# The prologue of a cross-attention and feed-forward kernel in another order: K projected and stacked ahead of the mixing of Q's weights

## The chip, the core and the metric

One core of one Trainium2 chip. The time is device microseconds of one execution. Engines are called as in the profile: PE is TensorE's matmuls and PEld its weight loads, DVE is VectorE, ACT is ScalarE, POOL is GpSimd, SP is SyncE, which here only issues transfers. All tensors are in f32.

## What is computed

Eight sequences of 128 tokens and 512 features. `x` is normalised and gives the queries, `ctx` gives keys and values. Each head's features come in groups of four, and a small 4x4 matrix per head mixes each group of q, k and v. After attention and its output projection a gated feed-forward layer with 1376 hidden units follows. Cut to what matters:

```python
def proj(x, W, bias):
    y = (x @ W.T + bias).reshape(b, s, H, dk, M)          # H=16, dk=8, M=4
    return jnp.transpose(y, (0, 2, 1, 3, 4))
def interfere(x):
    return x + 0.1 * amp[0] * jnp.einsum('bhsdi,hij->bhsdj', x, interference)
qh, kh, vh = interfere(proj(q, Wq, bq)), interfere(proj(k, Wk, bk)), interfere(proj(v, Wv, bv))
scores = jnp.einsum('bhqdm,bhkdm->bhqkm', qh, kh) / math.sqrt(dk)
out = jnp.einsum('bhqkm,bhkdm->bhqdm', jax.nn.softmax(scores, axis=3), vh)
...
x = x + attention(layernorm(x), ctx, ctx) @ Wo.T + bo
x = x + (silu(xn @ Wg.T) * (xn @ Wu.T)) @ Wd.T            # xn = layernorm(x)
```

## The kernel before

The mixing is linear in the features, so it is folded into the weights once, in the prologue. `BD` (128 x 4 x 128) holds, for each block of 128 features, a block diagonal matrix with 4x4 blocks: the identity plus 0.1 times the factor `amp` times a head's matrix. VectorE makes it from `mixs` (the matrices, by one small transfer on ScalarE's queue) and `amps` (the factor, by another one, L578): L699 scales the factor, L703 makes the 4x4 blocks, L707 spreads them over all of `BD` in one instruction. A job `("W", w, k)` multiplies one quarter of a weight matrix with `BD` (L1018, four matmuls in the program, each of which the profile shows as two); ScalarE then writes the result rounded to `WH` (L555) and VectorE the remainder to `WL` (L715). K's weights have index 0 in the names, Q's 1, V's 2. `("bias", w)` does the same to a bias (L1024).

All products in f32 are made of three such rounded products, high x high, low x high and high x low. `("proj", w, b)` is the projection of sequence b (L887, twelve matmuls of 512 columns); its operands are the context `cH`/`cL` for K and V, or the transposed normalised x, `xTH`/`xTL`, for Q. VectorE adds the bias into `kq` (L812). The job `stack` transposes `kq` (L1046), ScalarE and VectorE write `kqH` and `kqL`, and SP sends them to a scratch tensor in HBM (L442, three transfers of 256 KB). `stack_load` reads the scratch back in the layout that the scores want, 1 MB to `Kst` or `Qst` (L454), once the three have landed. The scratch also wants spare rows, written once by the three transfers of `spare_rows` (L395, L400).

Other jobs of the prologue: `split_ctx` splits the context `cin` (c_in), `norm` and `xn` normalise `xin` (DVE L726 to L730, POOL L518, DVE L806), `xT` transposes it (L1041), `cin` and `xin` have SP load the next sequence, `biasT` and `bias_dot` (L1030, L1035) make the constant part of the output, `Wo` splits the output weights on ScalarE and GpSimd.

The order is written out by hand in `plan()`: a list of jobs for each step, the prologue being steps -2 and -1, and every engine walks the same lists and does its own part of each job, in that order. PSUM banks are dealt to the jobs in turn, so a job waits until the bank's former user has been read. From step 0 on, TensorE starts every step with `scores(g)` (L952, L961): at step 0 it needs both `Kst` and `Qst` of sequence 0. Ahead of everything TensorE makes `WARM` transposes of the identity (L969), whose result is not used.

SP issues at the start, in this order: four quarters of `Wk`, `x` of sequence 0, the context of sequence 0, four quarters of `Wq`, `Wv`, `Wo`, the bias, the spare rows, and then what the lists say. All these transfers go through one queue, q1.

Of the kernel before, what the change touches and what calls it, by code (L numbers as in the profile page):

```python
# [7 lines left out]
ALU = mybir.AluOpType  # L8
AX = mybir.AxisListType

P = 128
B, S, D = 8, 128, 512
H, M, DK = 16, 4, 8
KB = D // P
# [17 lines left out]
KW, QW, VW = range(3)  # L32
RC = 4
FIRST = -2
WARM = 18
LEAD = 5
# [3 lines left out]
def region_last(r):  # L40
# [7 lines left out]
                split_ctx=-5, cin=-4, half_k=-1, proj_k=0, stack_k=1, load_k=3, half_v=5, proj_v=6)  # L48
# [42 lines left out]
def plan():  # L91
# [6 lines left out]
    W = lambda w: [("W", w, k) for k in range(KB)]  # L98
    for job in (*W(KW)[:2], ("norm", 0), *W(KW)[2:], ("split_ctx", 0), ("bias", KW), ("bias", QW), ("xn", 0),
                ("cin", 0), *W(QW)[:1], ("xT", 0), ("vpad",), ("xin", 0), *W(QW)[1:], ("proj", KW, 0), ("half", QW, 0),  # L100
                ("stack", KW, 0), ("proj", QW, 0), ("stack", QW, 0), ("stack_load", KW, 0), ("stack_load", QW, 0)):
        place(-2, *job)
    for job in (("norm", 1), *W(VW)[:1], ("xn", 1), *W(VW)[1:2], ("xT", 1), ("xin", 1), *W(VW)[2:], ("split_ctx", 1),
                ("cin", 1), ("bias", VW), ("proj", KW, 1), ("biasT",), ("Wo",), ("bias_dot",)):
        place(-1, *job)
# [49 lines left out]

def build(nc, x, ctxT, Wq, Wk, Wv, WoT, bq, bk, bv, bo, mix, amp, WgT, WuT, WdT, out):
    steps, at = plan()
# [41 lines left out]
    with ExitStack() as ctx:  # L199
# [57 lines left out]
        WH[3], WL[3] = sb("WH3", [P, KB, D], F32R), sb("WL3", [P, KB, D], F32R)  # L257
        mixs = sb("mixs", [P, KB, M])
        amps = sb("amps", [P, 1])
# [46 lines left out]

        mix_in, amp_in, bias_in, bo_in = [sem(n) for n in ("mix_in", "amp_in", "bias_in", "bo_in")]
        wkq_in = [[sem(f"wkq_in{w}{k}") for k in range(KB)] for w in range(2)]
# [70 lines left out]
        def _(sp):  # L379
            columns = lambda v: v.rearrange("(k p) c -> p k c", p=P)  # L380
            for w, W in ((KW, Wk), (QW, Wq)):
                for k in range(KB):
                    sp.dma_start(Wn[w][:, :, k * P:k * P + P], columns(W)[:, :, k * P:k * P + P]
                                 ).then_inc(wkq_in[w][k], 16)
                if w == KW:
                    sp.dma_start(xin[:, :], x[0]).then_inc(x_in, 16)
                    sp.dma_start(cin[:, :, :], columns(ctxT[0])).then_inc(c_in, 16)
            sp.dma_start(Wn[VW][:, :, :], columns(Wv)).then_inc(w_in[VW], 16)
# [118 lines left out]
        def _(pool):  # L507
# [4 lines left out]
                               pattern=[[-1, P]], channel_multiplier=1).then_inc(pool_setup, 1)  # L512
            pool.wait_ge(mixed, 3)
            pool.memset(Kst[slot(2)][0:ROWGROUPS, :, :, :].bitcast(F32), 1.0).then_inc(ones_set, 1)
# [37 lines left out]
        def _(act):  # L552
# [24 lines left out]
            act.dma_start(mixs[:, :, :], mix.rearrange("(g p) j -> p g j", p=P)).then_inc(mix_in, 16)  # L577
            act.dma_start(amps[:, :], amp).then_inc(amp_in, 16)  # L578
            for w, bb in enumerate((bk, bq, bv)):
# [111 lines left out]
        def _(dve):  # L691
# [5 lines left out]
                              AX.X, ALU.add).then_inc(dve_setup, 1)  # L697
            dve.wait_ge(amp_in, 16)
            dve.tensor_scalar(amps[:, :], amps[:, :], 0.1, None, ALU.mult).then_inc(mixed, 1)  # L699
            dve.wait_ge(mix_in, 16)  # L700
            dve.wait_ge(mixed, 1)
            dve.wait_ge(dve_setup, 2)
            dve.scalar_tensor_tensor(out=mixs[:, :, :], in0=mixs[:, :, :], scalar=amps[:, 0:1],  # L703
                                     in1=eye[:, :].unsqueeze(1).broadcast_to([P, KB, M]), op0=ALU.mult, op1=ALU.add
                                     ).then_inc(mixed, 1)
            dve.wait_ge(mixed, 2)
            dve.tensor_tensor(BD[:, :, :].rearrange("p g (k j) -> p g k j", j=M),  # L707
                              mixs[:, :, :].unsqueeze(2).broadcast_to([P, KB, P // M, M]),
                              blk[:, :].unsqueeze(1).unsqueeze(3).broadcast_to([P, KB, P // M, M]), ALU.mult
                              ).then_inc(mixed, 1)  # L710

# [169 lines left out]
        def _(pe):  # L881
# [88 lines left out]
            for g in steps:  # L970
# [18 lines left out]
                for j in at.get(g, []):  # L989
# [23 lines left out]
                    if j[0] == "W":  # L1013
                        _, w, k = j
                        pe.wait_ge(w_in[w] if w == VW else wkq_in[w][k], 16)
                        pe.wait_ge(mixed, 3)
                        for f in range(KB):
                            last = pe.matmul(ps[:, f * P:f * P + P], Wn[w][:, f, k * P:k * P + P], BD[:, f, :],  # L1018
                                             start=True, stop=True)
                    if j[0] == "bias":  # L1020
                        pe.wait_ge(bias_in, 48)
                        pe.wait_ge(mixed, 3)
                        for f in range(KB):
                            last = pe.matmul(ps[:, f * P:f * P + P],  # L1024
                                             bcol[:, j[1], f:f + 1].broadcast_to([P, P]), BD[:, f, :],
                                             start=True, stop=True)
# [103 lines left out]
```

## Time and profile before

| | us |
|---|---|
| median of 3 runs | 431.15 (430.1 to 431.75) |
| the profiled execution | 432.98 |
| its span in the profile | 431.2 |
| first matmul that mixes weights | 6.88 |
| first matmul of the scores (step 0) | 41.92 |

| engine | busy, us | share of the span |
|---|---|---|
| PE | 408.7 | 95% |
| PEld | 319.4 | 74% |
| DVE | 259.9 | 60% |
| ACT | 170.3 | 39% |
| POOL | 57.0 | 13% |

The profile has no other core to compare with. Times in it run from the span's start; 1.8 us of the execution's own time lie outside the span.

### The profile page before, as it was taken

Reading aid. Unit: us, or ns where it says so; the run is one execution under the profiler, and the core shown is the slowest. Engines: PE = TensorE matmul, PEld = TensorE weight load, DVE = VectorE, ACT = ScalarE, POOL = GpSimd, SP = SyncE. Lnnn points to the kernel's source line nnn. Section 1 sums busy time; section 2 is a strip of 40 time slices with the busy share of each in tenths; the row PEclk is TensorE's granted clock in tenths of the full one; section 3 lists DMA queues with packets and bytes.
Section 4 is the critical chain, followed back from the end, with each engine's and each line's share of the span. In section 5 each row is a group of like instructions: output and inputs, shape, how many; then the busy total and the mean of one; then the engine's idle time right before and its main releaser. Section 6 shows DMA issues by size and latency. Waiting matters only on the chain. (4 is left out here: it accounts for less than half of the span.)

```text
span 431.2 us, 9142 instructions
## 1 busy us (share of the span) xinstructions
PE 408.7 (95%) x3614; PEld 319.4 (74%) x3614; DVE 259.9 (60%) x515; ACT 170.3 (39%) x374; POOL 57.0 (13%) x97
## 2 busy tenths in 40 slices
PE   7978999999999999997998999999999999999996
PEld 7965676777777777675766778688878888888875
DVE  2753887888988888878788566744522224222212
ACT  1533246555655555464565654333311111111110
POOL 2402322221221231222122100000000000000000
PEclk9999999999999999999899999999999999999999
DMA  8976775766686576499543143494030005000002
GB/s 210 351 208 232 220 249 176 227 197 204 220 247 196 141 238 233 144 342 305 180 135 87 68 113 133 150 340 127 1 98 0 0 2 192 5 0 0 2 0 97
DMA packets 64370, 65.44 MB, mean 152 GB/s; under 512 B 7000, under 2 KB 50008, under 8 KB 62264
## 3 DMA queue, kind: packets, MB, share of 16 engines
q1 hardware_dynamic: 61176, 64.30, 46.5%
q0 software_dynamic: 2048, 0.54, 0.6%
q8 instruction: 29, 0.48, 0.5%
q10 hardware_dynamic: 1104, 0.02, 0.1%
q14 instruction: 13, 0.11, 0.1%
HBM read 43.20 MB, written 22.02 MB: 151 GB/s over the span
## 5 line engine op out<-in xcount | busy, mean ns | idle before, releaser
L590 ACT ACTIVATE PT<-PS 128x512 f32<-128x512 f32 x128 | 69.5, 595 | 72.5 <-PE PS L961 70.6
L759 DVE TENSOR_REDUCE mx<-PS 128x4 f32<-128x512 f32 x128 | 82.1, 683 | 22.7 <-PE PS L952 22.4
L546 POOL DMA_DIRECT2D Qst<-nmT x64 | 36.9, 580 | 154.0 <-ACT nmT L555 153.8
L952 PEld LDWEIGHTS PS<-Kst,Qst 24*128 24x128 f32 x512 | 33.6, 186 | 26.3 <-issue 21.3
L736 DVE SCALAR_TENSOR_TENSOR cin<-xin,PS 128x512 f32<-128x512 f32 (+1 forms) x22 | 15.1, 687 | 58.9 <-ACT xin L575 58.8
L952 PE MATMUL PS<-Kst,Qst 24*128 24x128 f32 x512 | 42.5, 284 | 2.9 <-DMA Qst<-nmT 1.6
L961 PE MATMUL PS<-Qst,Kst 26*128 26x128 f32 x512 | 42.5, 284 | 0.0
L575 ACT ACTIVATE xin<-PS 128x512 f32<-128x512 f32 (+1 forms) x22 | 13.2, 598 | 65.9 <-PE PS L887 63.9
L984 PE MATMUL PS<-PT,Vpad 128*32 128x128 f32 x1024 | 37.9, 277 | 0.4 <-ACT reg L597 0.4
L887 PE MATMUL PS<-x2H,gH 128*128 128x512 f32 (+1 forms) x88 | 35.1, 399 | 1.4 <-DVE kq L744 1.1
L961 PEld LDWEIGHTS PS<-Qst,Kst 26*128 26x128 f32 x512 | 33.5, 186 | 1.8 <-issue 1.8
L887 PE MATMUL PS<-x2H,uH 128*128 128x512 f32 (+1 forms) x88 | 34.9, 396 | 0.0
L887 PE MATMUL PS<-x2H,gL 128*128 128x512 f32 (+1 forms) x88 | 34.4, 391 | 0.0
L887 PE MATMUL PS<-x2H,uL 128*128 128x512 f32 (+1 forms) x88 | 34.4, 390 | 0.0
L887 PE MATMUL PS<-x2L,gH 128*128 128x512 f32 (+1 forms) x88 | 34.4, 390 | 0.0
L887 PE MATMUL PS<-x2L,uH 128*128 128x512 f32 (+1 forms) x88 | 34.3, 390 | 0.0
L744 DVE SCALAR_TENSOR_TENSOR kq<-cin,PS 128x512 f32<-128x512 f32 (+1 forms) x22 | 15.1, 686 | 25.6 <-PE PS L887 25.2
L887 PE MATMUL PS<-WH,cH 128*128 128x512 f32 x64 | 28.1, 438 | 1.2 <-DVE cL L715 1.2
L984 PEld LDWEIGHTS PS<-PT,Vpad 128*32 128x32 f32 x1024 | 25.0, 109 | 4.3 <-ACT reg L597 0.7
L887 PE MATMUL PS<-WH,cL 128*128 128x512 f32 x64 | 25.7, 402 | 0.0
L887 PE MATMUL PS<-WL,cH 128*128 128x512 f32 x64 | 25.6, 400 | 0.0
L887 PEld LDWEIGHTS PS<-x2H,gH 128*128 128x128 f32 (+1 forms) x88 | 16.3, 185 | 5.9 <-DVE kq L744 1.4
(125 smaller groups left out, 783.7 us busy)
## 6 DMA issues: line engine op xcount, KB each, us to landing
stack_scratch<-kqH SPq DMA_DIRECT2D x32, 256.0 KB, 2.9
Kst<-stack_scratch SPq DMA_DIRECT2D x8, 1024.0 KB, 5.5
Qst<-stack_scratch SPq DMA_DIRECT2D x8, 1024.0 KB, 5.0
stack_scratch<-kqL SPq DMA_DIRECT2D x16, 256.0 KB, 3.2
fin<-in_WgT_dram SPq DMA_DIRECT2D x10, 256.0 KB, 3.2
fin<-in_WuT_dram SPq DMA_DIRECT2D x10, 256.0 KB, 4.2
fin<-in_WdT_dram SPq DMA_DIRECT2D x10, 256.0 KB, 4.5
xin<-in_x_dram SPq DMA_DIRECT2D x8, 256.0 KB, 6.0
```

The costliest lines, as they stand in the source:

```text
L546: pool.dma_start(Qst[slot(j[1])][RROWS + p:P:SLOT, u, :, :].bitcast(F32), nmT[q % 2][4 * M * p:4 * M * (p + 1), :].bitcast(F32)).then_inc( ...
L575: act.activation(th[0:mj, :], PS[0:mj, GUBANK[n][0], :], ACT.Tanh, scale=0.5).then_inc(th_ready, 1)
L590: act.activation(PT[e % PTN][:, k, :, :], PS[:, 2 + k, :].rearrange("p (c t) -> p c t", c=4), ACT.Exp, scale=DK ** -0.5).then_inc(exp_read ...
L736: dve.scalar_tensor_tensor(out=hu[0:mj, :], in0=th[0:mj, :], scalar=1.0, in1=PS[0:mj, GUBANK[n][0], :], op0=ALU.add, op1=ALU.mult).then_in ...
L744: dve.scalar_tensor_tensor(out=hf[0:mj, :], in0=hu[0:mj, :], scalar=0.5, in1=PS[0:mj, GUBANK[n][1], :], op0=ALU.mult, op1=ALU.mult).then_i ...
L759: dve.tensor_reduce(mx[:, 2 * i + k, :], PS[:, k, :].rearrange("p (m t) -> p m t", m=M), AX.X, ALU.max, negate=True).then_inc(max_ready, 1)
L887: last = pe.matmul(out_, lhs(l, i), rhs(r, i), start=(i == k == 0), stop=(i == n - 1 and k == 2))
L952: last = pe.matmul(PS[:, h, m * S:m * S + S], Q[SLOT * q:SLOT * q + RROWS, u, m, :], K[SLOT * q:SLOT * q + RROWS, u, m, :], start=True, st ...
L961: last = pe.matmul(PS[:, 2 + h, m * S:m * S + S], K[SLOT * q:SLOT * q + SROWS, u, m, :], Q[SLOT * q:SLOT * q + SROWS, u, m, :], start=True ...
L984: last = pe.matmul(PS[32 * m:32 * m + 32, 4, 0:S], Vpad[b % 2][:, h, m, :], PT[v % PTN][:, h % 2, m, :], start=(h % PER == 0), stop=(h == ...
```

## The change

The jobs of steps -2 and -1 are listed in another order. All of K's path (mixing of its weights, the biases, projection, stack and load of the stack) stands ahead of Q's, with one exception: the first quarter of Q's weights is mixed between K's projection and its stack. The context is loaded and split ahead of x. `split_ctx` and `norm` of sequence 1 move from step -1 to step -2, the first half of Q's projection is no longer a piece of its own, and `bias` of V stands inside the mixing of V's weights. The factor comes as a fifth column of the mixing matrix, so the transfer of `amps` is gone. `BD` is written in four instructions of 128 columns, and each mixing matmul waits for its own piece. `WARM` is 16 in place of 18.

```diff
@@
-WARM = 18
+WARM = 16
@@
-    for job in (*W(KW)[:2], ("norm", 0), *W(KW)[2:], ("split_ctx", 0), ("bias", KW), ("bias", QW), ("xn", 0),
-                ("cin", 0), *W(QW)[:1], ("xT", 0), ("vpad",), ("xin", 0), *W(QW)[1:], ("proj", KW, 0), ("half", QW, 0),
-                ("stack", KW, 0), ("proj", QW, 0), ("stack", QW, 0), ("stack_load", KW, 0), ("stack_load", QW, 0)):
+    for job in (*W(KW), ("split_ctx", 0), ("norm", 0), ("bias", KW), ("bias", QW), ("xn", 0), ("cin", 0), ("proj", KW, 0),
+                ("xT", 0), ("vpad",), ("xin", 0), *W(QW)[:1], ("stack", KW, 0), ("stack_load", KW, 0), *W(QW)[1:],
+                ("split_ctx", 1), ("norm", 1), ("proj", QW, 0), *W(VW)[:1], ("stack", QW, 0), ("stack_load", QW, 0)):
         place(-2, *job)
-    for job in (("norm", 1), *W(VW)[:1], ("xn", 1), *W(VW)[1:2], ("xT", 1), ("xin", 1), *W(VW)[2:], ("split_ctx", 1),
-                ("cin", 1), ("bias", VW), ("proj", KW, 1), ("biasT",), ("Wo",), ("bias_dot",)):
+    for job in (("xn", 1), *W(VW)[1:2], ("bias", VW), *W(VW)[2:3], ("xT", 1), ("xin", 1), *W(VW)[3:], ("cin", 1),
+                ("biasT",), ("proj", KW, 1), ("Wo",), ("bias_dot",)):
         place(-1, *job)
@@
-                    sp.dma_start(xin[:, :], x[0]).then_inc(x_in, 16)
                     sp.dma_start(cin[:, :, :], columns(ctxT[0])).then_inc(c_in, 16)
+                    sp.dma_start(xin[:, :], x[0]).then_inc(x_in, 16)
@@
-            act.dma_start(amps[:, :], amp).then_inc(amp_in, 16)
@@
-            dve.wait_ge(amp_in, 16)
-            dve.tensor_scalar(amps[:, :], amps[:, :], 0.1, None, ALU.mult).then_inc(mixed, 1)
             dve.wait_ge(mix_in, 16)
+            dve.tensor_scalar(amps[:, :], mixs[:, 0, M:M + 1], 0.1, None, ALU.mult).then_inc(mixed, 1)
@@
-            dve.tensor_tensor(BD[:, :, :].rearrange("p g (k j) -> p g k j", j=M),
-                              mixs[:, :, :].unsqueeze(2).broadcast_to([P, KB, P // M, M]),
-                              blk[:, :].unsqueeze(1).unsqueeze(3).broadcast_to([P, KB, P // M, M]), ALU.mult
-                              ).then_inc(mixed, 1)
+            for f in range(KB):
+                dve.tensor_tensor(BD[:, f, :].rearrange("p (k j) -> p k j", j=M),
+                                  mixs[:, f, 0:M].unsqueeze(1).broadcast_to([P, P // M, M]),
+                                  blk[:, :].unsqueeze(2).broadcast_to([P, P // M, M]), ALU.mult).then_inc(mixed, 1)
@@
-                        pe.wait_ge(mixed, 3)
                         for f in range(KB):
+                            pe.wait_ge(mixed, 3 + f)
                             last = pe.matmul(ps[:, f * P:f * P + P], Wn[w][:, f, k * P:k * P + P], BD[:, f, :],
                                              start=True, stop=True)
```

TensorE's rows from the start of the mixing to the first stack, before. `Wn0` and `Wn1` are K's and Q's weights, `WH0` K's mixed ones; a stack is the transposes of `kq`.

```order
L1018 MATMUL PS<-BD,Wn0 128x128 x16
L1024 MATMUL PS<-BD,bcol 128x128 x8
L1018 MATMUL PS<-BD,Wn1 128x128 x4
L1041 MATMUL PS<-ident,xin 128x128 x4
L1018 MATMUL PS<-BD,Wn1 128x128 x12
L887 MATMUL PS<-WH0,cH0 128x512
...
L887 MATMUL PS<-WH1,xTH 128x512
...
L1046 MATMUL PS<-ident,kq 128x128 x4
```

And after, as far as V's first quarter and Q's stack.

```order
L1016 MATMUL PS<-BD,Wn0 128x128 x16
L1022 MATMUL PS<-BD,bcol 128x128 x8
L885 MATMUL PS<-WH0,cH0 128x512
...
L1039 MATMUL PS<-ident,xin 128x128 x4
L1016 MATMUL PS<-BD,Wn1 128x128 x4
L1044 MATMUL PS<-ident,kq 128x128 x4
L1016 MATMUL PS<-BD,Wn1 128x128 x12
L885 MATMUL PS<-WH1,xTH 128x512
...
L1016 MATMUL PS<-BD,Wn2 128x128 x4
L1044 MATMUL PS<-ident,kq 128x128 x4
```

K's projection stands directly behind the biases, and all of Q's mixing but one quarter now lies between K's stack and Q's projection, with nothing else between the last quarter and that projection.

SP's queue at the same place, as a difference. `kqH1` and `kqL1` are Q's stack, `Kst1` is the load of K's.

```order
 L442 DMA stack_scratch<-kqH0 128x4x128 x2
 L442 DMA stack_scratch<-kqL0 128x4x128
+L454 DMA Kst1<-stack_scratch 128x2048
 L442 DMA stack_scratch<-kqH1 128x4x128 x2
 L442 DMA stack_scratch<-kqL1 128x4x128
-L454 DMA Kst1<-stack_scratch 128x2048
 L454 DMA Qst1<-stack_scratch 128x2048
```

The load of K's stack has moved ahead of the three writes of Q's.

## Rows read from the trace of the kernel before

**Rows 1.** Windows: us, busy us of the engine (matmuls), granted clock, DMA share, GB/s.

```profile
6.88:41.92 35.04, 30.34 (x184) 1.00 0.86 278
```

**Rows 2.** Windows of PE, PEld, DVE, ACT, POOL: attention part, and the rest.

```profile
41.92:275.50 233.58, 222.23 (x2747) 166.76 (x2747) 188.36 (x396) 124.82 (x300) 47.56 (x79) 0.99 0.61 192
275.50:431.20 155.70, 152.01 (x668) 123.59 (x666) 52.09 (x79) 30.10 (x53) 0.00 (x0) 1.00 0.19 63
```

**Rows 3.** Timeline of the start: start, us, engine, line, operation, [idle before <-releaser].

```profile
0.74 0.50 ACTq L577 DMA_DIRECT2D mixs<-in_mix_dram  x1
...
1.57 4.10 PE L969 MATMUL PS<-ident 128*128 128x128 f32 x18 [1.57 <-POOL ident L511]
...
5.51 0.15 DVE L699 TENSOR_SCALAR amps<-amps 128x1 f32<-128x1 f32 x1 [3.39 <-DMA amps<-in_amp_dram]
...
6.05 0.69 DVE L707 TENSOR_TENSOR BD<-mixs,blk 128x512 f32<-128x512 f32 x1
...
6.88 5.39 PE L1018 MATMUL PS<-BD,Wn 128*128 128x128 f32 x32 [1.21 <-DVE BD L707]
```

**Rows 4.** DMA issues of the first 3 us: count, size, us from issue to landing.

```profile
mixs<-in_mix_dram ACTq DMA_DIRECT2D x1, 8.0 KB, 3.7
```

**Rows 5.** Windows of the weight loads (PEld) that go with mixing matmuls (L1018).

```profile
7.00:8.00 1.00, 1.00 (x6) 1.00 1.12 344
...
11.00:12.00 1.00, 1.00 (x10) 1.00 1.22 296
```

**Rows 6.** Timeline from 12 to 44 us, PE, ACT and DVE.

```profile
15.65 2.84 PE L1018 MATMUL PS<-BD,Wn 128*128 128x128 f32 x24
...
18.25 0.47 PE L887 MATMUL PS<-WH,cH 128*128 128x512 f32 x1
...
18.53 0.60 ACT L555 ACTIVATE WH<-PS 128x512 fp32r<-128x512 f32 x1 [0.30 <-PE PS L1018]
...
19.17 0.69 DVE L715 TENSOR_TENSOR WL<-PS,WH 128x512 fp32r<-128x512 f32 x1 [0.20 <-ACT WH L555]
...
21.28 0.69 DVE L812 TENSOR_TENSOR kq<-PS,bias 128x512 f32<-128x512 f32 x1 [1.42 <-PE PS L887]
...
27.35 1.16 PE L1018 MATMUL PS<-BD,Wn 128*128 128x128 f32 x8 [0.52 <-DVE kqL L715]
...
38.32 3.67 PE L1035 MATMUL PS<-Wn,bvT 128*128 128x512 f32 x8 [0.73 <-DVE kq L812]
...
43.83 0.68 DVE L726 BATCH_NORM_STATS2 stats<-xin 128x6 f32<-128x512 f32 x1
```

**Rows 7.** Windows of all engines; the last two numbers are DMA share and GB/s.

```profile
4.00:21.00 17.00, 15.59 (x104) 14.57 (x103) 9.10 (x17) 7.70 (x13) 6.30 (x10) 1.00 1.06 329
...
22.00:24.00 2.00, 2.00 (x12) 1.69 (x11) 0.29 (x1) 0.60 (x1) 0.00 (x0) 1.00 0.01 2
...
25.00:38.00 13.00, 9.39 (x64) 8.14 (x64) 7.82 (x19) 4.48 (x8) 0.56 (x1) 1.00 1.01 330
```

**Rows 8.** Timeline of SP's queue, the stacks of sequence 0.

```profile
24.67 0.55 SPq L442 DMA_DIRECT2D stack_scratch<-kqL  x1
...
28.29 0.63 SPq L454 DMA_DIRECT2D Kst<-stack_scratch  x1
31.05 0.33 SPq L454 DMA_DIRECT2D Qst<-stack_scratch  x1
...
33.05 0.59 SPq L431 DMA_DIRECT2D xin<-in_x_dram  x1
```

**Rows 9.** DMA issues of 23 to 34.5 us, with us to landing.

```profile
stack_scratch<-kqL SPq DMA_DIRECT2D x2, 256.0 KB, 3.3
...
Kst<-stack_scratch SPq DMA_DIRECT2D x1, 1024.0 KB, 5.8
...
Qst<-stack_scratch SPq DMA_DIRECT2D x1, 1024.0 KB, 7.3
...
xin<-in_x_dram SPq DMA_DIRECT2D x1, 256.0 KB, 7.0
```

## What the change does to the time: the prediction

> **What bounds the kernel now.** I read three views, in this order. First the windows. From the first mixing matmul at 6.88 us to the first scores at 41.92 TensorE is busy 30.34 of 35.04 us [rows 1]: 4.70 us of idle, in a stage where every engine waits for another in turn. In the attention part it is busy 222 of 234 us, and behind it 152 of 156 [rows 2]. So whatever brings the first scores forward moves all that stands behind them, as far as no transfer comes too late for it. What the change is worth is the shift of 41.92.
>
> Second the timeline of the start. The mixing waits for `BD`, and `BD` for the factor: the matrices, issued at 0.74, need 3.7 us [rows 4] and are there at 4.44, but L699 starts at 5.51, when the factor lands [rows 3]. Then 5.51 to 6.88 goes to L699, L703, all 512 columns of L707 (0.69) and the handover. The mixing itself is slow at first: 6 weight loads in the us from 7 to 8, 10 in that from 11 to 12 [rows 5], of one and the same form. The granted clock reads 1.00 in both, but the pace is that of 1.2 GHz in the first and of 2.4 GHz in the second. The 32 matmuls take 5.39 us against 2.84 for 24 later [rows 3, 6], so the low level costs 1.6 to 1.7 us there. The transposes ahead were at the low pace too (18 in 4.10 us), and TensorE stood idle for 1.21 us between them and the mixing.
>
> Third the transfers. From 4 to 21 us the DMA engines are saturated (share 1.06), from 22 to 24 they do nothing (0.01), from 25 to 38 they are saturated again (1.01) [rows 7]. The pause is there since K's stack comes late; the second stretch carries both stacks, written and read back.
>
> **The change, part by part.** All in the profiled execution, against its 41.92.
>
> *Start.* The transfer of `mixs` has as many pieces as before, of 20 bytes for 16; I leave it at 4.44, with up to 0.3 more as a bound. From L699's start to L707's is 0.54 us, from L707's end to the first matmul 0.14 [rows 3]. A piece of 128 columns is between L699's 0.15 (one column) and 0.69; on the line between the two it is 0.3. So the mixing starts at 4.5 + 0.54 + 0.3 + 0.14 = 5.45 (5.3 to 6.1), 1.4 earlier. The other pieces, 0.3 each, lie under two matmuls at 0.21 each at the low pace; at the full pace the cover is short by some 0.1 apiece. The sixteen transposes end at about 5.2, so the idle time ahead of the mixing shrinks from 1.2 us to 0.3.
>
> *K's path.* With a low stretch as costly as before the mixing takes 5.2 us of issue and the two biases, 16 matmuls of the same form at the full pace of 0.112 (2.84 for 24 with the tail of the last [rows 6]), 1.8: 12.45. K's projection needs the last `WL` and the context's remainder: 0.2 behind the last mixing matmul ScalarE starts (0.60), then splits the context, then VectorE has 0.69 for it [rows 6]. That is 10.65 + 0.2 + 0.6 + 0.6 + 0.7 + 0.15 = 12.9: a stop of 0.5 that was not there before. Projection 2.8 (18.25 to 21.28 with the drain [rows 6]), transposes of x 0.5, Q's first quarter 0.9, K's stack 0.45: 17.6. Before, `kq` of K stood at 21.28; now it is written at about 15.9.
>
> *Q's path.* Three quarters of mixing, 2.7: 20.3. Here is a cover that is gone. Before, the last quarter's `WL` was written at 19.17 [rows 6] under K's projection. Now Q's projection stands right behind the last quarter and waits for ScalarE and VectorE: 0.2 + 0.6 + 0.69 + 0.15 = 1.6. It starts at 21.9 and ends at 24.7. V's first quarter (0.9) covers `kq` but for 0.15; stack 0.45: 26.2. V's second quarter takes the bank of the first and waits until it is read, as at 27.35 before (0.52 [rows 6]); now one stack is between them and the wait is ScalarE's and VectorE's 1.5 less 0.45, 1.05: 27.25.
>
> *The rest.* Three quarters 2.7, V's bias 0.9, x 0.45, bias transposes 0.5, K's projection of sequence 1 2.8, `bias_dot` 3.6 (0.43 a matmul, 3.67 [rows 6]), no stop that I can name: 38.2. The stops add up to 3.3 where there were 4.7, since V's remainders, the context of sequence 1 and V's bias now have something beside them.
>
> *The clock.* I kept the 1.65 of the low level in this. TensorE now is nearly without a break from 1.57 us on, and the low stretch could end up to 0.9 us' worth sooner; I take half, 0.5. **The first scores come at 37.7, a shift of 4.2.**
>
> *Do the transfers allow it?* The first queue of loads is the same (but for the factor) and ends at about 22. K's three writes are issued at 18.5 and stand right behind it. Between 22 and 24 nothing ran [rows 7]; at the pace of 25 to 38 (330 GB/s, less for the writes in small pieces, which I put at 0.9 us each by the 3.3 of the last [rows 9]) they land at 24.7. `Kst` may then be issued: before, it was issued at 28.29, with landing 5.8 later behind three writes [rows 8, 9]. Alone it has 0.9 of latency and 2.8 of data: 28.4. Q's writes, issued from 26.9, queue behind it: 31.4. `Qst`: 0.9 and 2.8, and 1 us for the slowest of sixteen engines: 36.1. That is 1.6 before TensorE wants it. SP now stands at the load of `Kst` from 19 to 24.7 with Q's writes behind it, but these are not ready before 26.9. The third x was issued at 33.05 and took 7.0, to 40.1 [rows 8, 9], and L726 read it at 43.83 [rows 6]; now it lands at 38 and is wanted at 39.6. So the transfers cost nothing as long as these margins of 1.6 us stand.
>
> 432.98 - 4.2 = 428.8 for the profiled execution, which lies 1.8 above the median; 431.15 - 4.2 = **427.0**.
>
> **Rivals.** *The warm-up transposes don't raise the clock.* They ran at the low pace for all of 4.10 us [rows 3], and the pace rose only at some 3.3 us of mixing [rows 5]; against it speaks that the 1.2 us of idle behind them could have done the same. If only mixing counts and the clock rises where it did before, at about 10.2, then 22 matmuls run at 0.213 and the other 26 (with the biases) at 0.112: the biases end at 13.1 in place of 12.45, the scores come at 38.8, shift 3.1: 428.1. The Trainium skill ("TensorE: Matmul & The Clock Gate", Part 4: PE-mode transpose) has such a rule: a transpose does not count as busy time for the clock. By that rule the time would be this rival's; the trace agrees as far as it goes, since no transpose ahead of the mixing ran at the full pace.
>
> *The clock is up at once.* The low stretch ends near 6.8 and the whole 0.9 is had: 38.2 - 0.9 = 37.3, and the stops, which I sum by the step, come out 0.4 shorter: shift 5.0, 426.1.
>
> *The loads in a row.* `Kst` and `Qst` shared the engines with other transfers before; if each takes its row's time all the same, the chain is 24.7 + 5.8 + 2.8 + 7.3 = 40.6 [rows 9], and TensorE waits for `Qst`. The shift is 1.3: 429.85. For it: writes and loads can no longer overlap, since Q's writes now stand behind `Kst`. Against it: both rows contain the time of what was queued ahead.
>
> *The same chain, later, and slower than before.* If K's writes gain nothing from their early issue, since the queue ahead of them is longer than I take it, and land at 27.9 as before (24.67 + 3.3), the chain in a row ends at 43.8, 1.9 us after the old start of the scores: 433.0. From 26.0 on for that landing this chain costs more than it saves. The idle 22 to 24 us speaks against it: the queue was empty then.
>
> *The gain doesn't last.* VectorE is at its limit in the first steps of attention; should half the shift be lost there, the time is 429.1. Against it: the work per step is the same.
>
> **How the numbers follow.** 0.50 for the forecast (426.4 to 427.7), 0.19 for the transposes that don't count (428.1), 0.09 for the clock at once (426.1), 0.12 for the loads in a row (429.85), 0.05 for the late chain (433.0), 0.05 for the gain that doesn't last. A measurement here can tell about 0.5%, 2.2 us, from no change, so faster is below 429.0. Faster: 0.50 + 0.19 + 0.09 = 0.78. Slower, over 433.3: the late chain where its loads take a little more than their rows, and some unnamed wait, 0.04. The same: 0.18, from the rest of that chain, the loads in a row and half the gain lost. The range goes from 425.4 (the clock at once and a start at 5.3) to 429.4, which takes in a start at 6.1 with the late clock (428.8) and the lost half, and leaves out the two chains, 0.17.
>
> **What would show it.** L699's successor starting at about 4.5 and the first mixing matmul at 5.45; VectorE's `kq` of K at 15.9; the stop of 1.6 in front of Q's projection; DMA busy without a pause at 22 to 24; `Kst` issued at 24.7, `Qst` at 31.4; the first scores at 37.7, and the rest behind it, 389 us from the first scores to the end of the span as before. If that has grown, the gain was spent in attention. If `Qst` lands after TensorE has ended `bias_dot`, the transfers bound it. If ten weight loads in a us are seen only from about 10 us on, the transposes don't count.

## The result, and the profile after

The changed kernel takes 428.45 us (median of 7 runs, 426.07 to 429.40), the kernel before 431.75 us beside it (7 runs, 430.1 to 432.63). The ratio is 0.992, with an interval of 0.9892 to 0.9947: 3.4 us less, 2.3 to 4.7. The prediction was 427.0 and 425.4 to 429.4. The profiled execution took 428.6 us, its span is 426.8 us.

| | before | after |
|---|---|---|
| first mixing matmul, us | 6.88 | 5.11 |
| `kq` of K written from | 21.28 | 14.58 |
| `kq` of Q | 24.47 | 23.47 |
| first scores | 41.92 | 36.60 |
| from the first scores to the end of the span | 389.3 | 390.2 |
| span | 431.2 | 426.8 |

So the first scores come 5.3 us sooner, the end 4.4 us sooner, and the median of the runs is 3.3 us lower. These are three different numbers, and much of what follows is about the two differences.

The windows, as in [rows 1] and [rows 2]: us, busy us of PE, PEld, DVE, ACT and POOL, granted clock, DMA share, GB/s.

```profile
5.11:36.60 31.49, 28.91 (x187) 24.45 (x186) 18.42 (x38) 13.87 (x22) 10.44 (x12) 1.00 0.95 303
36.60:271.20 234.60, 222.57 (x2747) 166.70 (x2747) 188.66 (x396) 124.91 (x300) 45.76 (x79) 0.99 0.61 193
271.20:426.80 155.60, 151.99 (x668) 123.60 (x666) 52.12 (x79) 30.07 (x53) 0.00 (x0) 1.00 0.20 63
```

TensorE idles 31.49 - 28.91 = 2.6 us ahead of the scores in place of 4.7. The attention part has grown by 1.0 us (233.58 before).

The start, as in [rows 3].

```profile
4.21 0.15 DVE L698 TENSOR_SCALAR amps<-mixs 128x1 f32<-128x1 f32 x1 [2.09 <-DMA mixs<-in_mix_dram]
...
4.67 0.90 DVE L706 TENSOR_TENSOR BD<-mixs,blk 128x128 f32<-128x128 f32 x4
...
5.11 4.35 PE L1016 MATMUL PS<-BD,Wn 128*128 128x128 f32 x32
```

The four pieces of `BD` overlap: they take 0.90 us together, 0.2 for each behind the first. The mixing takes 4.35 us, a us less than before. Its pace in weight loads, as in [rows 5], shows why: the low pace ends within the second us.

```profile
5.20:6.20 1.00, 1.00 (x6) 1.00 1.21 295
6.30:7.30 1.00, 1.00 (x11) 1.00 1.22 298
```

The stops of TensorE and the other rows that answer to [rows 6].

```profile
11.56 0.47 PE L885 MATMUL PS<-WH,cH 128*128 128x512 f32 x1 [0.32 <-DVE cL L713]
...
14.58 0.69 DVE L810 TENSOR_TENSOR kq<-PS,bias 128x512 f32<-128x512 f32 x1 [0.93 <-PE PS L885]
...
20.45 0.47 PE L885 MATMUL PS<-WH,xTH 128*128 128x512 f32 x1 [1.46 <-ACT WH L555]
...
25.73 1.16 PE L1016 MATMUL PS<-BD,Wn 128*128 128x128 f32 x8 [0.80 <-DVE WL L713]
...
36.60 0.66 PE L950 MATMUL PS<-Kst,Qst 24*128 24x128 f32 x8
```

0.32 ahead of K's projection, 1.46 ahead of Q's, 0.80 behind Q's stack. Nothing waits anywhere else until the scores.

The transfers, as in [rows 7] to [rows 9]: two windows, SP's queue, and landing times.

```profile
22.00:24.00 2.00, 2.00 (x14) 1.77 (x13) 1.57 (x5) 0.00 (x0) 0.56 (x1) 1.00 0.43 128
25.00:38.00 13.00, 12.27 (x74) 9.42 (x75) 6.73 (x16) 5.26 (x8) 4.51 (x1) 1.00 0.86 294
```

```profile
23.53 0.33 SPq L454 DMA_DIRECT2D Kst<-stack_scratch  x1
...
30.95 0.33 SPq L454 DMA_DIRECT2D Qst<-stack_scratch  x1
```

```profile
Kst<-stack_scratch SPq DMA_DIRECT2D x1, 1024.0 KB, 5.1
Qst<-stack_scratch SPq DMA_DIRECT2D x1, 1024.0 KB, 4.9
```

The pause of 22 to 24 us is half filled; what is left lies between the landing of K's writes, at 23.5, and the first data of `Kst`. `Qst` lands at 30.95 + 4.9 = 35.85, 0.75 us ahead of the first scores.

### The profile page after: what moved, and what is told of

It reads as the page before. It is cut to its first block and busy times, and to the rows that moved or that the text cites. A ratio compares the mean times of both kernels' runs of the same rounds, so it can differ in the third digit from the quotient of the medians.

```text
span 426.8 us, 9139 instructions
## 1 busy us (share of the span) xinstructions
PE 407.0 (95%) x3612; PEld 318.0 (75%) x3612; DVE 260.6 (61%) x518; ACT 170.1 (40%) x374; POOL 56.9 (13%) x97
## 5 line engine op out<-in xcount | busy, mean ns | idle before, releaser
L757 DVE TENSOR_REDUCE mx<-PS 128x4 f32<-128x512 f32 x128 | 82.2, 684 | 21.5 <-PE PS L950 21.3
L885 PE MATMUL PS<-x2H,gH 128*128 128x512 f32 (+1 forms) x88 | 35.1, 399 | 1.4 <-DVE kq L742 1.1
```

What stands on the lines that cost most here:

```text
L757: dve.tensor_reduce(mx[:, 2 * i + k, :], PS[:, k, :].rearrange("p (m t) -> p m t", m=M), AX.X, ALU.max, negate=True).then_inc(max_ready, 1)
L885: last = pe.matmul(out_, lhs(l, i), rhs(r, i), start=(i == k == 0), stop=(i == n - 1 and k == 2))
```

## Where 0.9 us went: step 53

I numbered the steps of attention by VectorE's reductions of the scores (L759 before, L757 after) and compared their starts in both traces. The shift is 5.3 us for the first ten steps, 5.1 at step 50, 4.5 at step 54 and 4.4 at the end. The place is a wait of TensorE at the scores of step 53. Before, on the timeline:

```profile
203.33 0.33 PE L952 MATMUL PS<-Kst,Qst 24*128 24x128 f32 x2 [1.59 <-DMA Qst<-nmT]
```

And in windows of TensorE alone (us, its busy us, granted clock, DMA share, GB/s):

```profile
202.00:204.00 2.00, 0.67 (x20) 1.00 1.15 373
204.00:206.00 2.00, 2.00 (x27) 0.69 0.90 355
206.00:208.00 2.00, 2.00 (x12) 0.50 1.11 339
```

After, on the timeline:

```profile
198.97 0.33 PE L950 MATMUL PS<-Kst,Qst 24*128 24x128 f32 x2 [2.29 <-DMA Qst<-nmT]
```

And in the same windows:

```profile
196.00:198.00 2.00, 0.68 (x9) 1.00 1.15 383
198.00:200.00 2.00, 1.03 (x32) 1.00 0.95 343
200.00:202.00 2.00, 2.00 (x21) 0.70 1.01 368
202.00:204.00 2.00, 2.00 (x23) 0.50 1.02 289
```

The scores want the shifts `nmT` of the maxima in `Qst`, two transfers of 8 KB that GpSimd issues. At this step they share the DMA engines (share 1.15) with the first feed-forward weights, the reload of x2 and the last `Kst`. TensorE waits 1.59 us before and 2.29 after, and behind the wait the granted clock is 0.50 (1.2 GHz, "half clock" below) for some 3.4 us, while TensorE is fully busy. The half clock is as long in both of these executions. What they differ by here is the wait, 0.70 us longer, and that with the 0.2 lost by step 50 makes the 0.9. Neither the wait nor the half clock was spoken of ahead of the result.

The clock of a whole execution can be read by this: 3.4 us at half clock out of some 430 make a mean of 0.996, 6.8 us make 0.992.

## The experiments

Every run was timed in 5 rounds against the kernel before; the profile of each is one execution.

**1. The new start alone.** The changed kernel with the old lists and the old order of the first loads.

```diff
-                    sp.dma_start(cin[:, :, :], columns(ctxT[0])).then_inc(c_in, 16)
                     sp.dma_start(xin[:, :], x[0]).then_inc(x_in, 16)
+                    sp.dma_start(cin[:, :, :], columns(ctxT[0])).then_inc(c_in, 16)
...
+    for job in (*W(KW)[:2], ("norm", 0), *W(KW)[2:], ("split_ctx", 0), ("bias", KW), ("bias", QW), ("xn", 0),
...
```

> The new start alone (factor in the matrices' transfer, BD in four pieces, 16 transposes ahead), with the old order of the jobs and of the first loads. My theory: the first mixing matmul stands at 5.11 as in the changed kernel, and the low stretch of the clock ends sooner, so the first scores come 2.5 to 3 us ahead of the old 41.92, at 39.0 to 39.4; the order would then be worth the remaining 2.5. Rival, the start moves only what waits for BD and the old stops take up the rest: first scores at 40.5 or later. Time about 0.995 of the kernel before by the first, 0.998 by the second.

Ratio 1.0009 (0.9989 to 1.0029). The first scores come at 38.78, 3.1 us ahead of 41.92 and a little sooner than the 39.0 to 39.4 of the first theory. The mixing takes 3.98 us: the pace was high almost from its start.

```profile
5.12 3.98 PE L1016 MATMUL PS<-BD,Wn 128*128 128x128 f32 x32
...
38.78 0.66 PE L950 MATMUL PS<-Kst,Qst 24*128 24x128 f32 x8
```

But the time gained nothing, which neither theory had. In the profiled execution 1.3 of the 3.1 us are lost again behind the first scores (span 429.4): the half clock at step 53 lasts 6.8 us there, from 200.0 to 206.9, where it lasted 3.4 before. In all twelve timed runs the granted clock of the whole is 0.991 or 0.996, never 1.00.

**2. The new order alone.** The kernel before with the new lists and the context loaded ahead of x.

> The new order of the jobs and of the first loads alone, with the old start (factor by a transfer of its own, BD in one piece, 18 transposes). My theory: the mixing starts at 6.88 at the low pace, TensorE's stops shrink as in the changed kernel (from some 4.7 to 2.9), and the first scores come at 39.5 to 40.2. Rival, the order does it all since it brings K's stack into the idle time of the transfers: first scores at 38 or sooner. Time about 0.995 of the kernel before by the first, 0.992 by the second.

Ratio 0.9956 (0.9933 to 0.9979). The first scores come at 37.44.

```profile
6.51 3.81 PE L1018 MATMUL PS<-BD,Wn 128*128 128x128 f32 x32 [0.86 <-DVE BD L707]
...
37.44 0.66 PE L952 MATMUL PS<-Kst,Qst 24*128 24x128 f32 x8
```

The rival's number for the scores, but not for its reason: the mixing did not start at the low pace here. The time is that of the first theory (0.995), not the rival's (0.992). The mixing takes 3.81 us, though this kernel has the start of the kernel before and its 18 transposes. In the profiled execution of the kernel before the same 32 matmuls took 5.39 [rows 3], and my comparison of two profiled executions had these 1.6 us inside.

Run 7 below has the same start once more, and its mixing took 5.50:

```profile
6.71 5.50 PE L1018 MATMUL PS<-BD,Wn 128*128 128x128 f32 x32 [1.04 <-DVE BD L707]
```

TensorE stood idle ahead of the mixing for 1.21 us before, for 1.04 in run 7 and for 0.86 here. Whether this stop decides or chance does, three profiles can't tell. That chance has a part is seen with the changed start, which hardly has that stop: in nine profiles with its 16 transposes the mixing took 3.81 to 5.03 us.

**3. No transposes ahead.**

```diff
-WARM = 16
+WARM = 0
```

> The changed kernel without the transposes ahead of the mixing (16 to 0). If transposes count for the clock, the pace rises later than the 6.24 of the changed kernel, at 8.5 us or beyond, and the first scores come 1 to 1.7 us later than its 36.60. Rival, only matmuls of another kind count: the pace rises within the same first us of the mixing, and the first scores stay at 36.6 within 0.3.

Ratio 0.9969 (0.9943 to 0.9996), against 0.992 for the changed kernel. The first scores come at 38.37.

```profile
5.08 6.16 PE L1016 MATMUL PS<-BD,Wn 128*128 128x128 f32 x32 [5.08 <-DVE BD L706]
```

The pace in windows of one us (weight loads alone: busy us of PEld, granted clock, DMA share, GB/s):

```profile
6.00:7.00 1.00, 1.00 (x6) 1.00 1.21 290
8.00:9.00 1.00, 1.00 (x6) 1.00 1.20 307
```

The mixing takes 6.16 us; the pace is still low from 8 to 9 us. In runs 1 and 2 it was high with nothing but transposes ahead. Transposes do raise the clock here, and the rival of the prediction that they don't has fallen. The first scores come 1.8 us later than in the changed kernel, just over the 1 to 1.7 that were expected.

**4. The stops filled.** In the changed kernel, two of V's quarters ahead of Q's projection and V's bias behind it.

```diff
-                ("split_ctx", 1), ("norm", 1), ("proj", QW, 0), *W(VW)[:1], ("stack", QW, 0), ("stack_load", QW, 0)):
+                ("split_ctx", 1), ("norm", 1), *W(VW)[:2], ("proj", QW, 0), ("bias", VW), ("stack", QW, 0),
+                ("stack_load", QW, 0)):
```

> The changed kernel with two of V's quarters mixed ahead of Q's projection and V's bias between that projection and Q's stack, so that the stop of 1.46 ahead of the projection and that of 0.80 behind Q's stack are filled. TensorE alone would come to the first scores at 34.8. My theory: the load of Qst, which landed at 35.85 in the changed kernel behind a saturated queue, is the next bound, so the first scores come at 35.9 to 36.2, a gain of at most 0.7. Rival, the load follows TensorE: it lands earlier too, and the first scores come at 35.0 or sooner.

Ratio 0.9945 (0.9918 to 0.9972). The stops of 1.46 and 0.80 are gone, a new one of 1.06 stands ahead of the second transposes of x, and TensorE is through at 35.7. The first scores come at 36.41, `Qst` having landed at 36.3, 0.2 us behind the range of 35.9 to 36.2.

```profile
27.57 0.63 PE L1040 MATMUL PS<-ident,xin 128*128 128x128 f32 x4 [1.06 <-DVE xin L805]
...
36.41 0.66 PE L951 MATMUL PS<-Kst,Qst 24*128 24x128 f32 x8 [0.67 <-issue]
```

The transfers are the next bound, as expected.

**5. The moment at which the clock rises, by itself.** The kernel before, with TensorE busy until the mixing.

```diff
-WARM = 18
+WARM = 26
```

> The kernel before with 26 transposes ahead of the mixing in place of 18, so that TensorE is busy from 1.57 us until the mixing starts at about 7. My theory: transposes raise the clock, so it is up before the mixing, the low stretch's 1.65 us go, and the first scores come at 40.3 to 40.7 in place of 41.92: of the 5.3 us between the two profiled executions some 1.4 are the hour at which the clock rose in the kernel before, and the rest is order and start. Time 0.3% under the kernel before at most, as part of its own runs rose early too. Rival, the hour of the clock doesn't matter since the stops take it up: 41.7 or later, time unchanged.

Ratio 1.0002 (0.9976 to 1.0029). The mixing takes 3.74 us and the first scores come at 40.17, just under the 40.3 to 40.7 that were expected.

```profile
6.74 3.74 PE L1018 MATMUL PS<-BD,Wn 128*128 128x128 f32 x32
...
40.17 0.66 PE L952 MATMUL PS<-Kst,Qst 24*128 24x128 f32 x8
```

So 41.92 - 40.17 = 1.75 us of the profile's 5.3 belong to the late rise of the clock (0.14 of it to a mixing that starts at 6.74), and order and start make 40.17 - 36.60 = 3.6. By themselves the order has 40.17 - 37.44 = 2.7 (0.2 of it from a mixing that starts at 6.51) and the start 40.17 - 38.78 = 1.4, both at a high pace nearly from the first mixing matmul on. That makes 4.1 together. The profile of the changed kernel still has some 0.6 us of low pace in its mixing, 4.35 against 3.74, but that is not what is missing, as run 6 shows.

The time did not fall, and two readings of that are possible. Either most executions of the kernel before have their clock up early anyway, or the 1.75 us were given back later. In the one profiled execution they were: its span is 430.5 us, 0.7 below the 431.2 of before, and at step 53 the clock falls. The windows of this kernel (us, busy us of PE, granted clock, DMA share, GB/s):

```profile
200.00:202.00 2.00, 0.54 (x12) 0.71 0.92 276
202.00:204.00 2.00, 2.00 (x37) 0.50 1.03 324
204.00:206.00 2.00, 2.00 (x9) 0.50 0.69 217
206.00:208.00 2.00, 2.00 (x27) 0.58 1.09 347
```

The executions with a whole clock speak for the first reading. The fastest of run 5 took 429.24 us at a clock of 1.00 for the whole, and the fastest of 24 of the kernel before beside it 429.25. Had the kernel before always paid for a late rise, its fastest would lie 1.75 higher. Among its 89 timed runs in my three series 43 have a clock of 1.00 (rounded, from 0.998), and 31 of these took 429.2 to 430.1. The other 12 took 431.0 to 432.3, which is where a late rise that is not given back would put them: the profile of run 7 is of this kind, with a mixing of 5.50, a clock of 1.00 and 432.03 us. That these 12 rose late is not shown, since run 5 has one of 431.3 at a clock of 1.00 too. But then both profiles of this start in the old order, that of the kernel before and that of run 7, would be of the lesser part.

**6 and 7. The burst at step 53 spread**, in the changed kernel and in the kernel before.

```diff
-LOADS = (49, 52, 57, 60, 67, 69, 73)
+LOADS = (49, 54, 57, 60, 67, 69, 73)
...
-            when = {1: SECOND, 2: THIRD}.get(b, OPERANDS)
+            when = {1: SECOND, 2: THIRD, B - 1: dict(OPERANDS, load_k=5)}.get(b, OPERANDS)
```

> The changed kernel with the burst of transfers near step 51 of attention spread: the load of the last Kst at step 53 (was 51) and that of the second feed-forward block at step 54 (was 52). In the changed kernel TensorE waits there 2.29 us for a transfer of nmT (1.59 in the kernel before) and runs 3.4 us at half clock right behind. My theory: part of the prologue's gain is given back at this place, so with the wait gone (under 0.8) the half clock goes too, the shift of 5.3 lasts to the end, and the time falls to 424 to 425.5. Rival, the half clock has nothing to do with the wait: it stays, and the time falls by 1.5 at most, to 427.

> The kernel before with the same burst spread. My theory: it gains less than the changed kernel does by it, since its wait is shorter and most of its runs have no half clock in attention: 0.5 to 2 us, to 429 or 430, so that the difference between this and the changed kernel so treated is 4 to 5.3 us. Rival, the burst costs both alike: the difference stays at the 3.3 measured for the change.

Ratios 0.9949 (0.992 to 0.9977) and 1.0002 (0.9984 to 1.002). The wait at step 53 is 1.21 us in the profile of the first, and no half clock follows in that execution (span 424.6), but in eight of ten timed runs the clock of the whole is below 1.00. The cure failed: moving 1.75 MB of transfers by two steps shortened the wait (1.21 against 2.29) and did not take it away, and the median did not fall. In the profile of the second the wait is 1.22 us, with no half clock behind it either. And the distance between the two is 0.5%, 2.3 us, not 4 to 5.3.

The first of these has the prologue of the changed kernel, and its profile shows what an early rise is worth there. The mixing took 3.90 us and K's writes were issued half a us sooner (16.49 against 17.02), but `Kst` was issued at 23.57, no sooner than the 23.53 of the changed kernel's profile. `Qst` was issued at 31.34 and landed at 36.4, and TensorE stood still until then:

```profile
36.50 0.66 PE L950 MATMUL PS<-Kst,Qst 24*128 24x128 f32 x8 [0.36 <-issue]
```

The row names no releaser; that it was `Qst` is read from its landing just ahead. So with an early rise in both kernels order and start are worth 40.17 - 36.50 = 3.7 us. The 0.4 that 4.1 has more are taken by the transfers, which did not come sooner with the mixing. The kernel before gains 1.75 us by an early rise, the changed one next to nothing.

**8. The scores of step 53 last.** In the changed kernel, TensorE does the rest of that step's work ahead of the scores that wait.

```diff
             for g in steps:
-                scores(g)
+                if g != 53:
+                    scores(g)
...
                     last.then_inc(job_ready, 1)
+                if g == 53:
+                    scores(g)
```

> The changed kernel with the scores of step 53, which wait 1.2 to 2.3 us for the transfer of nmT, behind the other work of that step (a region of the attention's products and half a projection, some 2.2 us of TensorE). My theory: the wait falls under 0.5 us and no half clock follows, so the time falls by 2 to 3 us in the runs that had both, to 425.5 to 426.5 as the median. Rival, the half clock comes from elsewhere and stays: 427 or more, a gain of 1 at most.

426.47 us (426.15 to 427.94, 6 runs), ratio 0.9899 (0.9869 to 0.993): the best of all. The first scores come at 36.57, as in the changed kernel; the gain is all behind them.

```profile
201.07 0.33 PE L950 MATMUL PS<-Kst,Qst 24*128 24x128 f32 x2 [1.37 <-DVE mx L757]
```

Its windows, with the columns of those of run 5:

```profile
197.00:199.00 2.00, 2.00 (x18) 1.00 1.15 348
199.00:201.00 2.00, 0.69 (x17) 1.00 0.88 334
201.00:203.00 2.00, 1.93 (x29) 1.00 1.12 348
203.00:205.00 2.00, 2.00 (x44) 1.00 0.53 159
```

The wait for `nmT` is covered; a step later stands one of 1.37 us for VectorE, more than the 0.5 I had expected, and no half clock follows it here. Four of the six timed runs have a clock of 1.00, against one of seven of the changed kernel. The intervals of the two kernels overlap, so how much of the 2 us is sure stays open, and run 12 speaks against a sure cure.

**9 and 10. The output weights loaded late**, behind the writes of Q's stack, in the changed kernel and with the filled stops of run 4.

```diff
-            sp.dma_start(Wn[3][:, :, :], columns(WoT)).then_inc(w_in[3], 16)
...
+                        if (w, b) == (QW, 0):
+                            sp.dma_start(Wn[3][:, :, :], columns(WoT)).then_inc(w_in[3], 16)
```

> The changed kernel with the 1 MB of the output weights loaded behind the writes of Q's stack instead of ahead of the second context. K's writes then land 2.7 us sooner (20.8), Kst at 26, Qst at 34.0, the context of sequence 1 3 us sooner. My theory: TensorE ends its own work at 36.6 in the changed kernel and doesn't wait for Qst (35.85), so the first scores stay at 36.3 to 36.7 and the time is unchanged within 0.3%. Rival, some wait for the transfers is hidden in TensorE's stops: first scores at 35.9 or sooner.

> The late output weights together with the filled stops of the run before (two of V's quarters ahead of Q's projection, V's bias behind it). There the first scores came at 36.41, 0.1 us behind the landing of Qst at 36.32, though TensorE alone would have been ready 0.7 us sooner. My theory: with Qst landed at about 34.5 TensorE's own work sets the start again, 35.4 to 35.7, 0.9 to 1.2 us ahead of the changed kernel. Rival, TensorE was not kept by Qst: 36.2 or later.

Ratios 0.9944 (0.9917 to 0.9972) and 0.9963 (0.9935 to 0.9991). The first scores come at 40.13 and 39.62. The first number lies outside theory and rival alike; the second is the rival's (36.2 or later), but not for its reason. I had not counted that `bias_dot` wants these weights.

The timeline and then the windows of the run without filled stops, columns as before:

```profile
34.83 5.37 PE L1034 MATMUL PS<-Wn,bvT 128*128 128x512 f32 x8 [1.98 <-DMA Wn<-in_WoT_dram]
```

```profile
36.00:38.00 2.00, 2.00 (x3) 0.50 0.92 337
38.00:40.00 2.00, 2.00 (x4) 0.64 0.22 69
```

A wait of 1.98 us, and behind it the same half clock as at step 53: eight matmuls take 5.37 us in place of 3.6. A wait of 2 us costs nearly 4.

**11. The output weights at the right place**, behind the writes of K's stack and ahead of the load of `Kst`, with the filled stops.

```diff
+                        if (w, b) == (KW, 0):
+                            sp.dma_start(Wn[3][:, :, :], columns(WoT)).then_inc(w_in[3], 16)
```

> The filled stops ahead of and behind Q's projection, with the output weights issued behind the writes of K's stack and ahead of the load of Kst. They then lie in the pause of 0.9 us ahead of that load and land at 24, nine us before they are wanted, where the late ones landed at 34.7 and made TensorE wait 1.9. My theory: Qst lands at 34 to 35, and the first scores come at 35.2 to 35.8, 0.8 to 1.4 ahead of the changed kernel. Rival, the queue holds the same bytes and Qst lands at 35.8 again: first scores at 36.2 or later.

Ratio 0.9926 (0.9895 to 0.9956). The first scores come at 35.17, 1.4 us ahead of the changed kernel, with `Qst` at 35.1: the output weights now lie in the pause ahead of `Kst`, which is issued at 21.93. The time is that of the changed kernel.

```profile
35.17 0.66 PE L952 MATMUL PS<-Kst,Qst 24*128 24x128 f32 x8 [0.32 <-issue]
...
198.20 0.47 PE L952 MATMUL PS<-Kst,Qst 24*128 24x128 f32 x2 [2.81 <-DMA Qst<-nmT]
```

The windows of the same run around step 53:

```profile
195.00:197.00 2.00, 0.39 (x4) 0.79 1.17 344
197.00:199.00 2.00, 0.80 (x16) 0.50 0.92 333
199.00:201.00 2.00, 2.00 (x33) 0.50 1.01 361
```

At step 53 TensorE waits 2.81 us, and the clock is at half from 196.2 on for 6.8 us, 2.0 of them still within the wait. What was won ahead of the scores is given back there in this execution. Of the twelve timed runs the two with the highest clock, 0.998, took 424.35 and 426.19 us. The first of these is 1.7 us below the fastest of the changed kernel, 426.07, and the second is not, so that the 1.4 us are had where the clock stays up is suggested by one run and not shown.

**12. Both.** Run 11 with the scores of step 53 last.

> The last two together: filled stops, the output weights behind K's writes, and the scores of step 53 last. My theory: the sum of both, first scores at 35.2 to 35.8 and no half clock in attention: 424.5 to 425.5, faster than both kernels. Rival, what is won ahead of the scores is lost in attention as before: 426.5 or more.

428.28 us (427.21 to 428.83, 7 runs), ratio 0.9931 (0.9905 to 0.9957). The first scores come at 36.45, not 35.2: the mixing took 4.86 us here against 3.81 in run 11, K's writes landed a us later and so did `Qst`, at 36.3. None of the seven runs has a clock of 1.00. In the profile the half clock stands behind a wait for VectorE of the same length as that of run 8:

```profile
201.66 0.33 PE L952 MATMUL PS<-Kst,Qst 24*128 24x128 f32 x2 [1.38 <-DVE mx L759]
```

From 202.1 on the clock is 0.50 for 3.4 us. So covering the wait for `nmT` does not by itself keep the clock up. The sum of the two gains did not come, the rival's number did.

## Why the prediction was right, and where it was not

*What bounds the kernel.* Right: TensorE's stops ahead of the scores set 41.92, they went from 4.7 to 2.6 us, and the first ten steps of attention moved rigidly by 5.3. The condition "as far as no transfer comes too late for it" was not met at step 53, by a transfer that I had not looked at.

*Start.* 5.45 was said, 5.11 came. The pieces of `BD` overlap, 0.2 each after the first where I had 0.3, and the matrices landed at 4.2 and not 4.44.

*K's path.* `kq` at 15.9 was said, 14.58 came: 0.35 from the start, 1.0 from the low stretch, which ended in the second us of the mixing.

*Q's path.* The cover that was gone was seen and sized: a stop of 1.6 said, 1.46 measured; 1.05 said, 0.80 measured. The order's net gain is 2.7 us where the clock rises early in both (runs 2 and 5).

*The transfers.* K's writes 24.7 said, 23.5 measured; `Kst` issued 24.7 and 23.53; `Qst` issued 31.4 and 30.95, landed 36.1 and 35.85. That the landings came out so near is in part luck. The 2.8 us of data for a load of 1 MB go with no row: at the 330 GB/s that the prediction takes for this stretch they would be 3.2. `Kst` took 5.1 us where 3.7 was said, and K's writes, 1.2 sooner than said, made up for it; `Qst` took 4.9 where 4.7 was said. The margin of 1.6 us was in fact 0.75, since TensorE came sooner, and runs 4 and 6 showed that the transfers bound the kernel right behind it.

*The clock.* This is the step that failed. The sum was 3.7 us for order and start, with 1.65 of low pace kept on both sides, and 0.5 for a clock that rises sooner, together 4.2. Order and start came out as sized, 3.6 in the profile and 3.7 with an early rise in both (runs 5 and 6), but in part by luck: the two alone add up to 4.1, and the transfers, which were to cost nothing, took the 0.4 back. The clock's term was not. It was 1.75 in the two profiled executions, and it is not a property of the change alone: the kernel before has executions with an early rise too, and by the times of its fastest runs they are the greater part. Where the clock stays up throughout, most of the 3.7 reaches the end. The middle of the lower 31 runs of before, 429.7, less 3.7 is 426.0. The one run of the changed kernel with a clock of 1.00 took 426.07, and the six such runs of runs 6 and 8, which have its prologue, took 426.15 to 426.75. That the typical execution of before rises early was not seen in a profile of it.

*The gain that doesn't last* had a chance of 0.05 and "the work per step is the same" against it. It is what happened in part: 0.9 us of 5.3 in the profile, all 1.4 in run 1, 1.2 of the further 1.4 in the profile of run 11. "The work per step is the same" holds, but the wait at step 53 is not the same: it goes from 1.1 to 2.8 us over the profiles, and the forecast had this loss at nothing. Nine of the fourteen profiles have a stop of TensorE of 1.47 us or more around this place, and the half clock came with each of them. Of the five whose longest is 1.11 to 1.38 us two have it (runs 1 and 12) and three don't (runs 6, 7 and 8).

The forecast of 427.0 lies between that 426.07 and the 428.45 of the median. It was counted from a median of 431.15; from the 431.75 measured beside the changed kernel the same shift gives 427.6, and the rest of 0.9 is of the size of this half clock coming more often than before. 43 of 89 runs of the kernel before have a clock of 1.00, 1 of 7 of the changed kernel, 0 of 12 in run 1; but 4 of 12 in run 2 and 3 of 9 in run 4, so that seven runs say little of how much more often. Why the new start should make it more frequent stays open.

*The transposes that don't count.* Fallen in run 3: the mixing took 3.98 and 3.81 us behind transposes alone, and 6.16 without them. The rule of the Trainium skill ("TensorE: Matmul & The Clock Gate", Part 4: PE-mode transpose), that a transpose does not count as busy time for the clock, does not hold for these transposes of f32; the measurement decides. The loads in a row and the late chain did not come either: `Kst` took 5.1 and `Qst` 4.9 us where the rows of before had 5.8 and 7.3.

## What to carry to other kernels

Two profiled executions can differ by the moment at which TensorE's clock rises, here by 1.6 us of mixing; compare the time of the first matmuls in both before any shift behind them is put down to the change, and make the clock equal in a run of its own if they differ. When a stage is shortened, look at every later wait for a transfer, since the gain can be spent there, and count a wait of 2 us as nearly 4 if the clock falls behind it, as in run 9. Where TensorE waited for a small transfer behind a burst, moving its other work of that step ahead of the wait gave the best time of all (run 8), though the half clock came all the same in run 12; moving the burst by two steps did not help.

## What was not expected of the hardware

Half clock for 3.4 or 6.8 us with waits of TensorE of 1.1 to 2.8 us, amid otherwise dense work. In the 3.4 us of the kernel before and of the changed one TensorE was busy throughout; in runs 5 and 11 the clock fell within the wait. Two transfers of 8 KB on GpSimd's queue, issued at 192.7 in the changed kernel, were not there for TensorE until 198.9, while the DMA engines were saturated by large ones; such transfers took 2.6 us as the median over that kernel.
